# The attention scores of image 1 made before the slot counts of image 0 on TensorE

**Trace summary.** The page is one execution under the profiler, slowest core; times in us unless marked ns, Lnnn a source line. Parts: engine busy times, 40 slices in busy tenths (PEclk is TensorE's granted clock), DMA queues, the critical chain, the costliest instruction groups (busy, mean ns, idle before and its releaser), DMA issues.

```text
span 1018.8 us, 9525 instructions
## 1 busy us (share of the span) xinstructions
PE 870.1 (85%) x2560; PEld 416.5 (41%) x2560; DVE 915.2 (90%) x857; ACT 635.3 (62%) x1064; POOL 877.3 (86%) x333
## 2 busy tenths in 40 slices
PE   6799988998899889988987898889888779569993
PEld 4233333333343334333433333333333234469982
DVE  6699999999999999999999999999999999756673
ACT  3766657675767576757665666566756443658872
POOL 3479999999999999999999999999999994367542
PEclk9989999999999999999999999999999888769997
DMA  3735265656565656565655353535364531022322
GB/s 92 308 124 233 97 227 161 223 151 226 163 224 149 225 163 222 154 224 162 221 152 224 119 214 114 219 121 212 115 240 185 207 101 44 25 65 86 115 84 79
DMA packets 60314, 164.83 MB, mean 162 GB/s; under 512 B 6773, under 2 KB 38789, under 8 KB 43877
## 3 DMA queue, kind: packets, MB, share of 16 engines
q1 hardware_dynamic: 57108, 159.02, 45.6%
q0 software_dynamic: 2496, 5.13, 1.5%
q10 hardware_dynamic: 656, 0.07, 0.1%
HBM read 147.46 MB, written 16.74 MB: 161 GB/s over the span
## 4 chain that ended last, share of the span: by engine, by line
DVE 36%; POOL 23%; issue 19%; PE 12%; ACT 6%; DMA 2%; DVEq 0%; SPq 0%; POOLq 0%; ACTq 0%
DVE ring L949 25%; POOL ring L493 13%; DVE ring L934 8%; PE da_ps L1483 4%; POOL dt L470 3%; PE y_ps L1491 3%; POOL u L473 3%; POOL ring L484 3%; PE y_ps L1330 2%; ACT da_ps L699 1%; ACT L648 1%; ACT L640 1%; DVE b_rep L1198 1%; ACT xi L640 1%; POOL slot_rows L555 1%
## 5 line engine op out<-in xcount | busy, mean ns | idle before, releaser
L493 POOL TENSOR_TENSOR ring<-ring,c_rep 128x2048 f32<-128x2048 f32 x127 | 572.5, 4531 | 20.9 <-DVE ring L949 20.3
L949 DVE TENSOR_TENSOR_SCAN ring<-da_ps,ring 128x1024 f32<-128x1024 f32 x256 | 570.6, 2270 | 7.6 <-ACT da_ps L699 7.6
L1330 PE MATMUL y_ps<-ring,ident 128*128 128x512 f32 x1024 | 485.0, 621 | 70.0 <-POOL ring L493 69.8
L699 ACT ACTIVATE da_ps<-dt,decay 128x512 f32<-128x512 f32 x512 | 330.2, 681 | 167.7 <-DVE ring L949 167.1
L1330 PEld LDWEIGHTS y_ps<-ring,ident 128*128 128x128 f32 x1024 | 197.5, 198 | 347.1 <-issue 231.0
L934 DVE TENSOR_TENSOR ring<-u_ps,b_rep 128x2048 f32<-128x2048 f32 x96 | 217.7, 2268 | 15.0 <-issue 14.5
L484 POOL TENSOR_TENSOR ring<-u,b_rep 128x2048 f32<-128x2048 f32 x32 | 145.3, 4541 | 1.3 <-DMA b_rep<-bc_rows 1.3
L1275 PE MATMUL work<-xpad,w_conv 128*128 128x512 f32 x240 | 119.3, 642 | 21.7 <-ACT xi L626 20.6
L1275 PEld LDWEIGHTS work<-xpad,w_conv 128*128 128x128 f32 x240 | 47.8, 205 | 89.6 <-issue 56.2
L568 POOL DMA_INDIRECT y_rows<-ring,idx_i x46 | 44.7, 972 | 37.9 <-DVE ring L1189 32.7
L851 ACT ACTIVATE ring<-da_ps,ring 128x128 f32<-128x128 f32 x184 | 52.5, 368 | 20.8 <-PE da_ps L1483 20.7
(11 more groups left out here) (259 smaller groups left out, 676.3 us busy)
## 6 DMA issues: line engine op xcount, KB each, us to landing
b_rep<-bc_rows SPq DMA_DIRECT2D x64, 1024.0 KB, 4.6
c_rep<-bc_rows SPq DMA_DIRECT2D x64, 1024.0 KB, 4.7
slot_rows<-pad_row SPq DMA_DIRECT2D x8, 1161.0 KB, 12.2
ring<-slot_rows SPq DMA_DIRECT2D x46, 64.5 KB
xpad<-in_L_ffn_W_dram SPq DMA_DIRECT2D x1, 2048.0 KB, 10.3
c_rep<-y_rows SPq DMA_DIRECT2D x8, 256.0 KB, 3.4
bc_rows<-xdbl SPq DMA_DIRECT2D x16, 64.0 KB, 2.0
out_dram<-b_rep SPq DMA_DIRECT2D x4, 256.0 KB, 2.3
```

The costliest lines, as they stand in the source:

```text
L493: pool.tensor_tensor(ring[:, step % RING, :], ring[:, step % RING, :], c_rep[:, g, :], ALU.mult).then_inc(cmul_done, 1)
L699: act.activation(da_ps[:, CH * (2 * p + i):CH * (2 * p + i) + CH], dt[:, n % 2, d, :], ACT.Exp, scale=decay[:, place(n)[0], d, s:s + 1]).t ...
L949: dve.tensor_tensor_scan(h, a, h, 0.0, ALU.mult, ALU.add).then_inc(scan_done, 1)
L1330: ins = pe.matmul(y_ps[d][:, :], ident[:, :], ring[:, step % RING, CH * i:CH * i + CH], start=False, stop=(SG * g + i == S - 1))
```

**Timings so far.**

- time, median of 3 runs: 1021.89 us (1020.7 to 1022.91)
- time of the profiled execution: 1020.62 us
- its span: 1018.8 us
- TensorE matmul busy: 870.1 us (85%)
- VectorE busy: 915.2 us (90%)
- ScalarE busy: 635.3 us (62%)
- GpSimd busy: 877.3 us (86%)
- TensorE busy between 862 and 878 us: 14.95 us, granted clock 0.89
- TensorE busy between 878 and 888 us: 0.54 us, granted clock 0.59
- TensorE busy between 904 and 911 us: 6.13 us, granted clock 0.54
- TensorE busy between 940 and 990 us: 49.22 us, granted clock 1.00

**Computes.**

```python
x = x + L0_conv(_gn(x), ...)            # selective scans, rows and columns, both ways
t = x.reshape(2, 1024, 128)
H = _ln_t(t)
Q = tanh(H @ fc_w.T + fc_b)             # (2, 1024, 128)
e = Q @ score_w                         # one score for each token
t = t + causal_attend(H, e)             # over the 2 images: image 0 keeps its own row,
                                        # image 1 mixes both rows by softmax of the scores
x2 = _ln_t(t)
top_p, top_idx = top_k(softmax(x2 @ Wr + br), 2)
xe = _ln_t(x2) * ln_g[e] + ln_b[e]
y = gelu(xe @ W1[e] + b1[e]) @ W2[e] + b2[e]
out = t + weighted sum of the two chosen experts' y
```

**Patch.** The call that makes the scores of image 1 moves from behind the slot counts of image 0 to ahead of them. Both write banks of their own, and no wait is changed.

```diff
             attend(2, 2)
             attend(3, 5)
             scores(0, 6)
+            scores(1, 1)
             slot_counts(0, 7)
-            scores(1, 1)
 
             pe.wait_ge(q_made, 3)
             turn_normal(xn_tok, 2, 2, "xn", xn_turned)
```

**Estimate beforehand.** The prediction took GpSimd's 16 scatters of image 0, without slack, then the expert tile loads and the TensorE-bound expert loop as the bound: 1021.9 + 1.8 = 1023.7 us, range 1022.3 to 1025.2 us.

**After the run.** About level: a run takes 0.31% more time than it did.

The changed kernel takes 1024.81 us in the median of 20 runs (1021.1 to 1026.97), the kernel before 1020.64 us in 20 runs (1018.24 to 1022.91). The ratio is 1.0031 with a 95% interval of 1.0022 to 1.0039: slower by 3.2 us, between 2.2 and 4.0 us. The ratio is not the quotient of the two medians, which are 4.2 us apart; the differences in this text go by the ratios. The profiled execution took 1024.44 us, its span is 1022.5 us.

The account below looks back on a forecast made before the run.

Parts of the forecast that it names:

- The main cause: Slot counts of image 0 start 1.8 us later behind image 1's scores; GpSimd's 16 scatters pass it to the experts.
- VectorE's delay stays hidden: VectorE's share of image 1 comes some 1.1 us later, but stays hidden under GpSimd's scatters and the tile loads.
- No later wait took the delay back: Behind the scatters, no later wait on something fixed in time takes back the 1.8 us; the expert loop starts later.
- the term of 1.8 us: At the swapped blocks, the counts' lateness of 1.8 us is the only cost added to 1021.9 us.
- within 0.2%: Outcome for the whole kernel: 1023.7 us, 0.17% slower, so inside the 0.2% bound; chance 0.60.
- the way to the slower side: TensorE's first expert tiles stay at half clock a tile more: about 1.6 us, 1025.3 us; slower by over 0.2%: 0.36.

**Why the prediction was right in its cause and short in its size.**

- **The main cause** was named rightly: the change makes the slot counts of image 0 wait for the 1.8 us of scores of image 1, and GpSimd's 16 scatters, the transfer of the last and the first tile's load pass that on to the experts. From the first score of image 0 to the first scatter the traces have 4.84 us before and 6.63 us after. With the scatters alone held back by 3.23 us and all other engines untouched, the kernel took 1024.2 us against 1021.3 us, 2.7 us more (1.5 to 3.8). The prediction quoted the chain that ended last for this string. That chain, in the kernel before, went by the scores of image 1, VectorE and ScalarE to the eighth scatter; only in the changed kernel does it run through the counts and all 16 scatters. The string had no slack all the same, as GpSimd paused 0.30 us between all its scatters.
- **VectorE's delay stays hidden**, as forecast. Its share for image 1 comes 1.1 us later by way of the counts, but at the first expert tile it waits 2.08 us for TensorE, against 0.70 us before. The 0.70 us would not have hidden it alone; the first tile, itself later, does.
- **No later wait took the delay back**, as forecast. There are eight profiles in all. From the first scatter to the end the three without a real delay (two of the kernel before, one with only the first score matmul of image 1 moved ahead) show 139.5 to 140.0 us, the five with one 140.2 to 140.5 us.
- **The step that failed is the term of 1.8 us as the whole sum.** The sum took the late counts for the only cost. It gave 1023.7 us (0.18% more, not 0.17%) and "within 0.2%" as the likeliest outcome; measured are 3.2 us (2.2 to 4.0), and 3.0 us (1.8 to 4.1) in a second series: slower by about 0.3%. The predicted range of 1022.3 to 1025.2 us held the time of 1024.81 us, but it was drawn from a time before of 1021.89 us, where the larger series has 1020.64 us. Set on 1021.89 us, the measured 3.2 us give 1025.1 us, barely inside: that it held was partly luck.
- **What is in the rest.** A part lies behind the scatters: 0.2 us in the pair of profiles, about 0.7 us in the means of all eight (140.3 against 139.7 us). As the way to the slower side the prediction had first tiles that stay at half clock for longer, and gave it 1.6 us. In that pair they do stay longer: the full clock is back 5.1 us behind the start of the first tile's matmuls before and 5.7 us after, and the third tile's matmuls start 5.35 and 5.71 us behind it. But it isn't seen to reach the end there: from the start of the first tile's matmuls (905.36 and 909.06 us) to the end both profiles show 113.44 us. Nor does the longer pause of TensorE alone decide it: with the scores of image 1 made four times TensorE had paused 5.09 us, against 3.97 us before, and the third tile's matmuls started 4.96 us behind the first's.
- **The other part, 0.7 to 1.2 us, may be the clock at the changed place; that is argued and not shown.** The prediction took all the work there at full clock. TensorE falls to half within a few microseconds of it, at different times in different executions (877.5 to 881.3 us in the eight profiles). In the two profiles of the changed kernel the fall came 0.7 us behind the counts and cost nothing. With the scores of image 0 made twice and nothing swapped, the same work is ahead of the counts; in that profile the fall came inside the scores, and the first scatter was 3.5 us later than before, not 1.8 us. That kernel took 1025.3 us against 1021.4 us, ratio 1.0034 (1.0022 to 1.0047), like the changed one. So 3 us and more can be lost with no call swapped. It does not show that the swap has no price, as in that profile the scores of image 1 were late too, by 5.1 us, and VectorE's string set the start of the experts. Nor do the other runs: with the scores of image 1 made four times the kernel took 12.4 us more (10.3 to 14.3) for counts 10.9 us later, which allows a fixed price of 1.4 us, and with one score matmul moved ahead it took 0.5 us more (-0.5 to 1.6).
- **What stays open.** That such executions make up the missing 0.7 to 1.2 us of the changed kernel was not seen in a profile of it, only in its neighbour. The timed runs whose clock is on record point the same way: with a mean granted clock of 0.945 or more the changed kernel took 1021.6 us in the mean of 4 runs and the kernel before 1020.4 us (16 runs), 1.2 us apart. Between 0.938 and 0.944 it is 1023.9 us (13 runs) against 1021.3 us (39), and below that 1025.3 us (15 runs) against 1022.7 us (9), each 2.6 us apart. So the excess is found where TensorE spent longer at half clock, but the clock is a mean over the whole execution and does not name the place. The 1.67 us by which the profiled execution of the changed kernel was already later ahead of the change are no effect that the runs could tie to it. Over the eight profiles the first score starts between 873.3 and 875.3 us in the four whose TensorE order has no or hardly any delay, and between 874.9 and 875.9 us in the four others. The two ranges overlap; their means differ by 1.4 us, and the runs don't tell whether that is chance. Of the spread one piece can be named: from the end of GpSimd's last scan multiply to the first score it takes 22.86 us in the three profiles in which TensorE kept the full clock, and 23.87 to 24.04 us in the five in which it ran at half clock for a stretch shortly before the scores. Both orders are in both groups.

The Trainium skill, in "TensorE: Matmul & The Clock Gate", under "What's actually happening", says that the same kernel shows a different number of slow matmuls from run to run, by the phase of the clock gate at its start. The traces agree: of the two profiles of the kernel before, one has TensorE at half clock from about 869.5 to 872.9 us, with four matmul instructions of 512 columns (L1419) in 3.40 us, and the other has no such stretch, with the same four, in two pairs, in 1.02 and 1.12 us. The fall behind it moves as well: worked out from the mean clock of its 2 us window it is at 879.8 us in the kernel before, at 880.6 us in the changed one and at 877.5 us with the scores of image 0 made twice.

The Trainium skill, in "DMA: Bandwidth & Descriptors", gives indirect transfers to GpSimd, under "Issuing engine by pattern". That fits the string here: 16 scatters on GpSimd alone, most of them 0.96 us long, and 0.30 us apart.

**What to carry to other kernels.**

Between two short blocks on an in-order engine, put first the one whose reader starts the longest serial string (here 16 scatters of 1.26 us each and the loads behind them). Swapping two neighbours is no neutral act: the one that moves back pays the other's full length, 1.8 us here, and may pay more where the clock falls in between. A string that stays hidden does so only up to its slack: here VectorE had 0.70 us, and with scatters 3.5 us late and scores of image 1 5.1 us late it was the string that counted. And when a forecast lies close to a bound, ask what the same work costs if part of it runs at half clock; in the runs here that only added.

**What the runs showed of the hardware that was not expected.**

TensorE's granted clock fell to half in the midst of back-to-back work. These are windows of the kernel before and of the changed one (stretch, its length, busy us and count of each engine with TensorE first, then the granted clock as the third number from the end). The first fall lies in a window in which the engine is booked as busy throughout, 2.00 of 2.00 us:

```profile
868.00:870.00 2.00, 2.00 (x18) 1.93 (x18) 1.41 (x6) 1.98 (x4) 0.00 (x0) 0.88 0.00 0
870.00:872.00 2.00, 2.00 (x4) 0.87 (x4) 1.76 (x8) 1.99 (x5) 0.00 (x0) 0.50 0.00 0
872.00:874.00 2.00, 2.00 (x5) 0.72 (x4) 1.44 (x6) 1.33 (x3) 0.00 (x0) 0.76 0.04 8
874.00:876.00 2.00, 2.00 (x20) 2.00 (x18) 0.13 (x2) 1.75 (x4) 0.00 (x0) 1.00 0.00 0
876.00:878.00 2.00, 2.00 (x20) 2.00 (x19) 1.19 (x6) 0.00 (x0) 0.00 (x0) 1.00 0.00 0
878.00:880.00 2.00, 0.29 (x3) 0.21 (x2) 1.33 (x9) 0.75 (x3) 1.17 (x1) 0.94 0.00 0
```

```profile
870.00:872.00 2.00, 2.00 (x13) 2.00 (x14) 1.30 (x5) 1.98 (x4) 0.00 (x0) 0.60 0.00 0
872.00:874.00 2.00, 2.00 (x6) 1.09 (x5) 1.76 (x7) 1.82 (x4) 0.00 (x0) 0.55 0.00 0
...
876.00:878.00 2.00, 2.00 (x20) 2.00 (x19) 0.24 (x2) 1.58 (x3) 0.00 (x0) 1.00 0.00 0
878.00:880.00 2.00, 1.97 (x18) 1.87 (x17) 0.00 (x0) 0.00 (x0) 0.00 (x0) 1.00 0.00 0
880.00:882.00 2.00, 0.00 (x0) 0.00 (x0) 1.55 (x8) 0.21 (x1) 0.00 (x0) 0.66 0.00 0
```

Each had a first stretch at 1.2 GHz (0.50) near 870 to 873 us, soon after 16 matmul instructions of 8 columns, was back at 2.4 GHz (1.00) for the scores and the counts, and fell again behind them, when the engine was idle. A second profile of the kernel before shows no such first stretch. With the scores made four times the second fall came at about 881.3 us in the midst of matmuls of one column, and they went from 20 to 11 in 2 us. So a row of matmuls can count as busy in the profile without a gap and the clock fall all the same, and what the row costs depends on where in it the fall comes.

The first scatter, too, started 1.1 us behind its indices (881.17 to 882.29 us) after GpSimd's long idle time, while the later group, after 1.92 us of idle time, started 0.28 us behind its own (900.98 to 901.26 us before). When its first scatter waited for ScalarE instead (done at 880.77 us), with the indices long known, it started 0.96 us behind (881.73 us). The cause of the longer start is not shown.
